# One-core audio tower layer: another order of the attention's steps on TensorE and VectorE, a bias row as one more key, and other first pairs of the FFN

### What is the reference?

```python
h = einsum(spliced(x), weight) + bias                 # 64 x 125 x 128
a = layernorm(h)
q, k, v = rotate(a @ Wq + bq), rotate(a @ Wk + bk), a @ Wv + bv
wei = softplus(where(causal, (k @ q.T) * C ** -0.5, -inf))
h = h + (wei @ v) @ Wp + bp
t = layernorm(h)
shared = sum over 2 experts of gelu(t @ sw1.T + sb1) @ sw2.T + sb2
cw = top 2 of softmax(t @ gate_w.T + gate_b)
routed = sum over 8 experts of cw * (gelu(t @ rw1.T + rb1) @ rw2.T + rb2)
out = h + shared + routed
```

### What was edited?

- On TensorE the q projection of the next group (`q_first`) is issued ahead of `pv`; qs, k and ks stay behind it. On VectorE the rotation of q moves ahead of `h2_out`.
- The bias row of `pv` was a matmul of its own. It is now row 125 of `v_tok`, loaded once, and row 125 of `wei` is set to ones once, so that the product runs over 126 keys instead of 125.
- The last write of the routing's second choice reads its operands strided and writes in order, instead of the other way about.
- Behind the last group's weights, VectorE does the second part's ranks ahead of `h2_out` of the last group, its slots behind the moments, and its table of tiles and the last `x_split` only inside the first FFN pairs. ScalarE does the last `x_norm` inside the first FFN pairs as well, behind four units of GELU. The last `t2` and `lg`, and the third part of the routing, move one pair back.
- The rank products and the last `t2` get other PSUM banks (`rank_banks`, `t2_bank`), with the waits that go with them.

```diff
@@ -89,6 +89,9 @@
         def lg_bank(g):
             return (qs_ps if g < NG - 2 else t1_ps)[0:T, 0:GROUP * E]
 
+        def t2_bank(g):
+            return (t2_ps if g < NG - 1 else s_ps).bitcast(F16)
+
         def shared_bank(n):
             return y_ps[0:T, 1 - n % 2, 0:2 * D]
 
@@ -97,7 +100,7 @@
 
         def rank_banks(h):
             n = PART_B[h] * E
-            bank = t2_ps if h < PARTS - 1 else t1_ps
+            bank = (t2_ps, h_ps, t1_ps)[h]
             return bank[0:T, 0:n], bank[0:T, n:2 * n]
 
         wt = sb("wt", [P, CTX, D], F32)
@@ -289,7 +292,7 @@
         def at(*steps):
             return range(steps[0], steps[-1] + 1)
 
-        N_FIRST, N_SETUP, N_ATT, N_ATT2 = 2, 6, 3, 4
+        N_FIRST, N_SETUP, N_ATT, N_ATT2 = 2, 6, 3, 5
         ROUTE_STEP = [n + 2 for n in PART_FIRST[1:PARTS]]
 
         def part_of(g):
@@ -441,6 +444,7 @@
             nc.gpsimd.memset(onesh[:], 1.0)
             nc.gpsimd.memset(ssq[:], 0.0)
             nc.gpsimd.memset(onesf[:], 1.0)
+            nc.gpsimd.memset(wei, 1.0)
             for h in range(PARTS):
                 last = nc.gpsimd.memset(keep[h][:], 1.0)
             last.then_inc(s_const, 1)
@@ -589,12 +593,14 @@
                     last = nc.tensor.transpose(t1_ps[:, b * T:(b + 1) * T], ln[0:T, b, :], ident[0:T, 0:T])
                 last.then_inc(s_t1, 1)
 
-            def qk(g):
+            def q_first(g):
                 done(eng, s_lnt, g + 1)
                 done(eng, s_v, g)
                 if g == 0:
                     eng.wait_ge(s_folded, 1)
                 nc.tensor.matmul(q_ps[:, 0:GT], wmat[:, 0, :], ln_t, start=True, stop=True).then_inc(s_qk, 1)
+
+            def qk_rest(g):
                 done(eng, s_lg, g - 2)
                 nc.tensor.matmul(qs_ps[:, 0:GT], wmat[:, 1, :], ln_t, start=True, stop=True).then_inc(s_qk, 1)
                 nc.tensor.matmul(k_ps[:, 0:GT], wmat[:, 2, :], ln_t, start=True, stop=True).then_inc(s_qk, 1)
@@ -629,27 +635,20 @@
                 done(eng, s_rp, 4 * (g + 1))
                 done(eng, s_v, g + 1)
                 done(eng, s_wei, g + 1)
-                if g == 0:
-                    add_bias_row(pv_ps, 2)
-                else:
-                    add_bias(pv_ps, 2)
                 for b in range(GROUP):
-                    last = nc.tensor.matmul(pv_ps[0:T, b * D:(b + 1) * D], wei[0:T, b * T:(b + 1) * T], v_tok[0:T, b, :],
-                                            start=False, stop=(b == GROUP - 1))
+                    last = nc.tensor.matmul(pv_ps[0:T, b * D:(b + 1) * D], wei[0:T + 1, b * T:(b + 1) * T], v_tok[0:T + 1, b, :],
+                                            start=True, stop=True)
                 last.then_inc(s_pv, 1)
-
-            t2_h = t2_ps.bitcast(F16)
 
             def t2(g):
                 done(eng, s_xt, g)
-                for h, step in enumerate(ROUTE_STEP):
-                    if g == step + 1:
-                        eng.wait_ge(s_rank_read, h + 1)
+                if g == ROUTE_STEP[0] + 1:
+                    eng.wait_ge(s_rank_read, 1)
                 done(eng, s_xlo, g + 1)
                 for h in range(2):
                     for b in range(GROUP):
                         c = h * 512 + b * P
-                        last = nc.tensor.transpose(t2_h[:, c:c + T], xsplit(g)[0:T, b, h, :], identh[0:T, 0:T])
+                        last = nc.tensor.transpose(t2_bank(g)[:, c:c + T], xsplit(g)[0:T, b, h, :], identh[0:T, 0:T])
                 last.then_inc(s_t2, 1)
 
             def lg(g):
@@ -670,9 +669,11 @@
 
             def ranks(h):
                 eng.wait_ge(s_chosen, h + 1)
-                if h < PARTS - 1:
-                    eng.wait_ge(s_xt, ROUTE_STEP[h] + 1)
-                else:
+                if h == 0:
+                    eng.wait_ge(s_xt, ROUTE_STEP[0] + 1)
+                if h == 1:
+                    eng.wait_ge(s_h, NG)
+                if h == 2:
                     eng.wait_ge(s_lg, NG)
                 for n, dst in enumerate(rank_banks(h)):
                     last = nc.tensor.matmul(dst, tri[0:T, n, 0:T], chosen[0:T, 0:PART_B[h] * E], start=True, stop=True)
@@ -685,7 +686,7 @@
                 if i - 2 in ROUTE_STEP:
                     ranks(ROUTE_STEP.index(i - 2))
 
-            pipeline([(qk, 0), (ranks_early, 0), (v_mm, 0), (h_first, 2, at(0, 1)), (h_rest, 2, at(0, 1)), (t1, 1), (h_first, 2, at(2, NG - 1)), (s_mm, 0), (h_rest, 2, at(2, NG - 1)), (fold_once, 0, at(-2)), (t2, -1), (lg, -2), (pv, 0)],
+            pipeline([(qk_rest, 0), (ranks_early, 0), (v_mm, 0), (h_first, 2, at(0, 1)), (h_rest, 2, at(0, 1)), (t1, 1), (h_first, 2, at(2, NG - 1)), (s_mm, 0), (h_rest, 2, at(2, NG - 1)), (fold_once, 0, at(-2)), (t2, -1), (lg, -2), (q_first, 1), (pv, 0)],
                      last=NG - 1)
 
             w8 = [w[:, :, :].bitcast(mybir.dt.uint8) for w in (whi, wlo)]
@@ -724,6 +725,7 @@
                 done(eng, s_xrt[par], n)
                 done(eng, s_xr[par], n + 1, 16)
                 if n == 0:
+                    eng.wait_ge(s_xt, NG)
                     eng.wait_ge(s_rank_read, PARTS)
                 for h in range(2):
                     for s in range(SUB):
@@ -752,9 +754,10 @@
                 if kind == "shared":
                     dst = shared_bank(n)
                     if par == 0:
-                        eng.wait_ge(s_h, NG)
                         if n % 2:
-                            eng.wait_ge(s_xt, NG)
+                            eng.wait_ge(s_xt, NG - 1)
+                        else:
+                            eng.wait_ge(s_rank_read, 2)
                         done(eng, s_ysh, n - 1)
                         if n >= SJA:
                             eng.wait_ge(s_yr[1 - n % 2], NTILES // 2)
@@ -794,13 +797,13 @@
             units(pe_step, -2, -1)
             lg(NG - 2)
             eng.wait_ge(s_h2, NG)
-            units(pe_step, -1, 0)
+            units(pe_step, -1, 1)
             t2(NG - 1)
-            units(pe_step, 0, 1)
+            units(pe_step, 1, 2)
             lg(NG - 1)
-            units(pe_step, 1, 4)
+            units(pe_step, 2, 5)
             ranks(PARTS - 1)
-            units(pe_step, 4, total_pairs)
+            units(pe_step, 5, total_pairs)
 
 
         @block.scalar
@@ -860,7 +863,7 @@
                     eng.wait_ge(s_wlo[1], 1 if g == GROUP_W2 else WGROUPS)
                 nc.scalar.activation(
                     xt_all[:, :, bass.ds(g * GT, GT)].rearrange("p h (b t) -> p h b t", b=GROUP),
-                    t2_ps.bitcast(F16).rearrange("p (h b t) -> p h b t", h=2, b=GROUP)[:, :, :, 0:T], ACT.Copy).then_inc(s_xt, 1)
+                    t2_bank(g).rearrange("p (h b t) -> p h b t", h=2, b=GROUP)[:, :, :, 0:T], ACT.Copy).then_inc(s_xt, 1)
 
             def logits_out(g):
                 done(eng, s_lg_mm, g + 1)
@@ -903,7 +906,8 @@
             for dst, src in first_loads:
                 eng.dma_start(dst, src).then_inc(s_first, 16)
             attention_loads = [(wmat[:], d["wmat"]), (colb[:], d["colb"]), (ident[:], d["ident"])]
-            table_loads = [(rope[:], d["rope"]), (maskl[:], d["maskl"]), (identh[:], d["identh"]), (gatew[:], d["gatew"])]
+            table_loads = [(rope[:], d["rope"]), (maskl[:], d["maskl"]), (identh[:], d["identh"]), (gatew[:], d["gatew"]),
+                           (v_tok[T:T + 1], d["rowb"][0:1, 2:3, :].to_broadcast([1, GROUP, D]))]
             assert len(attention_loads) == N_ATT and len(table_loads) == N_ATT2
             for dst, src in attention_loads:
                 eng.dma_start(dst, src).then_inc(s_att, 16)
@@ -912,7 +916,6 @@
             load_table(EXP_LN_TABLE)
             pipeline([(ln_out, 1), (gate_square, 0, at(-1)), (w1_squares, 0, at(0)), (x_norm, -1), (v_out, 0), (ln_t_out, 1), (softplus_abs, 0), (softplus_log, 0),
                       (h_out, 2), (x_t_out, -1), (logits_out, -2), (w1_squares, 0, at(-1)), (rest_squares, 0, at(0)), (w_high, 0, at(WFIRST, WFIRST + WGROUPS - 1))], last=NG - 1)
-            x_norm(NG - 1)
 
             def router_exp():
                 eng.wait_ge(s_chosen, PARTS)
@@ -964,12 +967,14 @@
             units(act_step, -2, -1)
             logits_out(NG - 2)
             units(act_step, -1, 0)
+            x_norm(NG - 1)
+            units(act_step, 0, 1)
             x_t_out(NG - 1)
-            units(act_step, 0, 1)
+            units(act_step, 1, 2)
             logits_out(NG - 1)
-            units(act_step, 1, 5)
+            units(act_step, 2, 6)
             router_exp()
-            units(act_step, 5, total_pairs)
+            units(act_step, 6, total_pairs)
 
 
         @block.vector
@@ -1163,7 +1168,8 @@
                 link_r(nc.vector.tensor_tensor(C, C, low, ALU.mult))
                 link_r(nc.vector.tensor_reduce(v, C, X, ALU.max))
                 link_r(nc.vector.tensor_tensor(oh[:, 1], low, over_e(v, nb), ALU.is_equal))
```

(36 more changed lines are left out.)

### Where does the old version spend its time?

How to read it: one execution, slowest core, us unless ns; L and a number is a source line. 1 busy time by engine, 2 the same in 40 slices (tenths; PEclk the granted TensorE clock), 3 DMA queues, 4 the chain that set the end, 5 groups by cost and what they waited for, 6 DMA issues and landing times.

```text
span 688.9 us, 20205 instructions
## 1 busy us (share of the span) xinstructions
PE 647.7 (94%) x7215; PEld 559.4 (81%) x7215; DVE 574.0 (83%) x1122; ACT 527.0 (76%) x1055; POOL 442.6 (64%) x348
## 2 busy tenths in 40 slices
PE   6799999899997599899999999999999999999994
PEld 4466767676765489799999999999999999999994
DVE  1388989888688679888888888889999989999996
ACT  1677877556655588898888888888888888888882
POOL 1422121126766568886888885888888888888880
PEclk9999999999999899999999999999999999999998
DMA  9658475232210111124444444444444433222221
GB/s 341 240 148 277 140 235 173 76 94 65 76 28 23 28 49 36 40 82 125 126 127 129 130 128 113 128 128 130 126 129 128 106 105 78 50 66 52 66 50 50
DMA packets 101477, 76.15 MB, mean 111 GB/s; under 512 B 20931, under 2 KB 96643, under 8 KB 101126
## 3 DMA queue, kind: packets, MB, share of 16 engines
q1 hardware_dynamic: 79680, 57.15, 27.5%
q0 software_dynamic: 20544, 16.68, 9.8%
q10 hardware_dynamic: 1158, 1.02, 0.5%
HBM read 39.18 MB, written 35.36 MB: 108 GB/s over the span
## 4 chain that ended last, share of the span: by engine, by line
PE 71%; DVE 18%; ACT 4%; issue 3%; DMA 2%; ACTq 1%; DVEq 0%; POOL 0%
PE y_ps L716 10%; PE y_ps L718 9%; PE y_ps L717 9%; PE pre_ps L702 9%; PE pre_ps L703 9%; PE pre_ps L704 9%; DVE flow L1066 4%; PE xp_ps L731 3%; PE y_ps L562 3%; PE pre_ps L637 3%; DMA gatew<-in_gatew 2%; ACT flow L929 2%; DVE h_all L1096 1%; PE xp_ps L625 1%; DVE st L1029 1%
## 5 line engine op out<-in xcount | busy, mean ns | idle before, releaser
L929 ACT ACTIVATE flow<-pre_ps,b,down 128x256 f32<-128x256 f32 (+1 forms) x608 | 292.4, 561 | 26.4 <-PE pre_ps L704 9.0
L504 POOL DMA_INDIRECT rows_all<-y_slots,pos x128 | 206.5, 1613 | 42.7 <-issue 42.7
L495 POOL DMA_INDIRECT x_slots<-rows_all,pos x128 | 188.1, 1470 | 54.3 <-issue 43.1
L716 PE MATMUL y_ps<-whi,flow 128*128 (+1 forms) x1216 | 216.1, 221 | 3.1 <-DVE flow L1250 2.9
L717 PE MATMUL y_ps<-wlo,flow 128*128 (+1 forms) x1216 | 214.5, 220 | 0.0
L718 PE MATMUL y_ps<-whi,flow 128*128 (+1 forms) x1216 | 214.4, 220 | 0.0
L1250 DVE SCALAR_TENSOR_TENSOR flow<-flow,up 128x1024 f16<-128x1024 f32 (+1 forms) x152 | 192.5, 1266 | 0.4
L1243 DVE TENSOR_SCALAR flow<-flow,up 128x1024 f16<-128x1024 f32 (+1 forms) x152 | 123.9, 815 | 46.5 <-ACT flow L929 34.8
L716 PEld LDWEIGHTS y_ps<-whi,flow 128*128 128x128 f16 (+1 forms) x1216 | 139.3, 115 | 9.2 <-DVE flow L1250 4.3
L717 PEld LDWEIGHTS y_ps<-wlo,flow 128*128 128x128 f16 (+1 forms) x1216 | 139.5, 115 | 1.0
L718 PEld LDWEIGHTS y_ps<-whi,flow 128*128 128x128 f16 (+1 forms) x1216 | 139.5, 115 | 0.0
(11 more groups left out here) (173 smaller groups left out, 1117.4 us busy)
## 6 DMA issues: line engine op xcount, KB each, us to landing
x_slots<-zeros SPq DMA_DIRECT2D x44, 256.0 KB, 4.8
xr_in<-x_slots SPq DMA_DIRECT2D x88, 128.0 KB
y_slots<-flow SPq DMA_DIRECT2D x88, 128.0 KB
flow<-in_x SPq DMA_DIRECT2D x8, 750.0 KB, 5.2
h_all<-in_x SPq DMA_DIRECT2D x12, 375.0 KB, 5.1
out<-h_all SPq DMA_DIRECT2D x16, 250.0 KB
rows_all<-in_rw SPq DMA_DIRECT2D x1, 2048.0 KB, 12.6
x_slots<-rows_all,pos POOLq DMA_INDIRECT x128, 3.5
```

The source lines that it names most:

```text
L495: nc.gpsimd.indirect_dma_start(x_slots[h], bass.IndirectOffsetOnAxis(ap=pos[0:T, b, k:k + 1], axis=0), rows_all[0:T, b, :], None).then_inc ...
L504: nc.gpsimd.indirect_dma_start(gat[0:T, g % GBUF, b, k, :], None, y_slots[h], bass.IndirectOffsetOnAxis(ap=pos[0:T, g * GROUP + b, k:k + 1 ...
L716: nc.tensor.matmul(dsts[t], h, hi, start=first and f == 0, stop=False)
L929: last = nc.scalar.activation(gel[:, par, f * TILE:f * TILE + n], pre_ps[:, par, f // 2, (f % 2) * TILE:(f % 2) * TILE + n], ACT.Gelu, bia ...
```

### What were the times without the change?

| what | before |
|---|---|
| median time of three runs | 691.48 us (689.63 to 692.1) |
| the profiled execution's own time | 690.74 us |
| its span in the trace | 688.9 us |
| TensorE busy | 647.7 us (94%) |
| VectorE busy | 574.0 us (83%) |
| ScalarE busy | 527.0 us (76%) |
| GpSimd busy | 442.6 us (64%) |
| TensorE and VectorE busy, 150 to 180 us | 28.55 and 23.88 of 30 us |
| TensorE and VectorE busy, 230 to 250 us | 15.09 and 12.45 of 20 us |
| TensorE busy, 280 to 500 us | 218.97 of 220 us |

### What happened to the run time?

Run time went down by 1.1%.

The change made the kernel faster: 684.83 us (median of 9 runs, 680.54 to 687.25) where the kernel before took 691.64 us (9 runs, 688.97 to 694.46). The ratio is 0.9887 with a 95% interval of 0.9859 to 0.9914, which is 7.8 us less (5.9 to 9.8; the medians differ by 6.8). The profiled execution's span is 682.3 us, where it was 688.9.

A forecast was written before the change was run, and what follows sets the result against it. VectorE and TensorE were taken to alternate in the attention, with TensorE 99% busy behind the transition. Ordinary groups 1, busy groups 5, write of the choices 0.5 and transition 5.5 make 12 us off 691.5, rounded to 680 (80%: 675 to 686).

The forecast's parts named there:

- Ordinary groups: Attention groups where TensorE arrives last: q order costs 0.49 us net and frees 0.64, about 0.15 us a group, 1 us in all.
- Busy groups: Attention groups that also split weights or route: VectorE arrives last and its 0.5 us idle goes; about ten groups, 5 us.
- The transition: From attention to FFN: GELU starts some 8 us sooner, moved work gives back 2 to 3 us, about 5.5 us stay.
- The gain does reach the end: Behind the transition: TensorE is 99% busy, so the transition's gain of about 5.5 us reaches the kernel's end.

### Why was the prediction right in direction and half as large again as the gain?

The forecast was 12 us off, of which 7.8 us (5.9 to 9.8) came by the ratio of the runs, 0.9887; the time, 684.83 us, lies near the slow end of the forecast range of 675 to 686. The main cause of the gain is twofold: a bias matmul less in each group of the attention, and ranks, slots and the last normalisation taken off the way from the attention to the FFN. With the bias as one more key alone the kernel took 686.12 us where before is 691.47 (0.83% less), and with the rearranged first pairs alone 687.44 us (0.70% less). The order of the q projection adds nothing that the times show: alone its ratio was 0.9984 (0.9956 to 1.0011). The attention's edits together (order of q, bias key and the new write of the choices) took 687.61 us, 0.59% less. The write of the choices was not run alone.

- Ordinary groups (the six whose period, from one `h2_out` to the next, was 12.31 us before): the forecast was that TensorE arrives last at the weights times values, that one projection ahead of it costs 0.84 us less 0.35 us for the bias matmul, and that 0.64 us of rotation leaves the path, so 0.15 us a group. The period fell from 12.31 to 12.19 us, 0.12 us. The mechanism was right, but the net came out partly by luck, as two terms were off in opposite directions. Without the bias matmul alone the period was 11.86 us, so that edit gave 0.45 us where 0.35 was forecast. The order of q alone made it 12.74 us, a loss of 0.43 us where 0.20 was forecast, and beside the bias key it costs 0.33 us (11.86 to 12.19). From q to the next matmul it took 1.02 us with the bias matmul and 0.92 without it, instead of 0.84, and the rotation freed 0.52 us instead of 0.64. So the order of q is a loss wherever TensorE arrives last.
- Busy groups: the forecast gave ten groups 0.5 us each, 5 us in all, because VectorE, with weights to split or tokens to route, would arrive last. This is the term that was most too large. Ahead of the last group only four groups gained 0.3 us or more (1.39, 0.42, 0.34 and 0.43 us, in all 2.6), and 0.41 us of the first is the cheaper write of the choices (0.87 to 0.46 us). Four of the five groups that split weights had the ordinary period of 12.31 us: the idle 0.53 us ahead of `h2_out` stands in TensorE-paced groups as well and does not say who arrives last. The period of each group from the trace before would have said it. In the last group the attention's edits alone gave 1.59 us (15.28 to 13.69). From group 1 to group 14 the gain was 3.15 us, where 6.5 had been forecast for the whole attention, both writes of the choices in this stretch (0.87 to 0.46 us and 1.03 to 0.51 us) included.
- The granted clock: the forecast had no term for it, and it moves these numbers by 1 to 2 us from one execution to another. Group 14 of the full change took 12.34 us at a mean granted clock of 0.86; in the kernel that differs only behind the attention it took 11.27 us at 1.00, and group 1 to group 14 took 161.89 us instead of 163.60. In the kernel with the first pairs alone, whose attention is that of before up to group 14, the same stretch took 168.20 us where before it took 166.75.
- The beginning: the forecast had no term for this either. Each of the two attention edits alone left group 1 at 12.4 to 12.7 us (12.02 before), but together they made it 15.83 us.
- The transition: GELU was to start some 8 us sooner, and 2 to 3 us were to be given back. Counted from `h2_out` of group 14 GELU started 8.57 us sooner (22.16 to 13.59 us), as forecast; 4.37 us of that stood at the tenth add of a shared expert's output to the residual (88.31 to 83.94 us), so 4.2 us were given back, and this term was 1.1 us too large. TensorE's new waits for VectorE's splits, 1.04 and 2.45 us, come to 3.5 us. The longer one comes of VectorE standing 2.24 us for the moved normalisation and then doing 2.6 us of moved work; with that work one pair later the third add came 3.76 us sooner. The two parts of the change also overlap in the last group: alone they took 1.59 and 2.48 us off its period, together 2.84.
- The gain does reach the end, as forecast: from the tenth add on, both traces take 384.55 and 384.56 us.

The times and the traces do not add up to the microsecond. The spans of the two traces differ by 6.6 us, but 2.9 us of that is that group 0 was reached sooner. In eight traces it was reached between 34.37 and 39.52 us, and two kernels with the same instructions up to there stand at the two ends, so it belongs to the execution. From group 0 to the end the full change's trace is only 3.7 us shorter, where the timed runs give 7.8 us (5.9 to 9.8). The nine timed executions of the full change had mean granted clocks from 0.977 to 0.990, and the profiled one, at 0.979, was among the lower; whether the others had the dip of the beginning is not known. The full change without its order of q took 682.78 us, ratio 0.9875 (0.9818 to 0.9933), and its trace has shorter groups (11.86 us) and the full clock in the beginning; whether it is faster than the full change is not settled, as the interval covers that of the full change.

### What carries over to other kernels?

In a software pipeline, compute each step's period from the trace before asking what an idle gap is worth: the same gap of 0.53 us stood in groups whose pace TensorE set. Putting one engine's work into its idle time is no gain by itself if it needs another engine's work ahead of the step that is late there; here, with the bias matmul still in place, it gave 0.52 us and cost 1.02. Work moved out of a transition is limited at both ends: too early it holds up the first units (2.45 us), one pair too late it holds up the next stage (6.80 us). Before a single trace is read stage by stage, compare it with one of a kernel that does the same there: here the same instructions differed by 1.7 us from group 1 to group 14, and the granted clock differed with them. The Trainium skill, page "Perfetto Trace Analysis", section "Optimization Strategy", says that the most contended engine can change over a kernel's stretches. Here the trace agrees in part: before the change no engine was near full from 230 to 250 us (TensorE busy 15.09, ScalarE 14.17 and VectorE 12.45 of 20 us), while from 280 to 500 us TensorE was, with 218.97 of 220 us.

### What did the runs show of the hardware?

- In the three kept traces of kernels with both attention edits TensorE waited 1.83 us early in the kernel, and the granted clock then fell; in the full change it was 0.50 from 40 to 46 us and the same 18 matmuls took 3.32 us instead of 2.13. In the kernels with one of the edits, with waits of 1.02 and 0.81 us at the same place, it stayed at 1.00. The three with both edits had group 1 at 15.83, 15.83 and 14.25 us.
- A wait of about this length does not always do it: behind a wait of 1.70 us in group 14 the clock fell in the full change (12.34 us for the group) and stayed at 1.00 in another kernel with the same attention (11.27 us).
- One more key cost nothing on TensorE: the product's median matmul took 273 ns with 125 and with 126 rows.
- The write of the choices took 1.03 us with a strided destination and 0.51 us with strided sources and a contiguous destination, for the same 125x192 elements; for 125x160 elements it took 0.87 and 0.46 us.
